# A GRU whose recurrent products take the kept part and the new part of the state separately

## What was changed

The new state is z*h + (1-z)*new. Instead of multiplying the gate weights with the finished state, the kernel multiplies them with the kept part `held` = z*h and with the new part `part` = (1-z)*new, each split into an fp16 high and low value. The products of the kept part (eight in a step) stand at the end of a step, those of the new part at the start of the next one. The fp32 state is still formed, by an addition, for the element-wise products and for the output.

```diff
# TensorE
+            def held_part(w, ps):
+                for hi_lo in (held_hi, held_lo):
+                    for weight in (w_lo, w_hi):
+                        pe.matmul(ps, weight[:, w, :], hi_lo[:, :], start=False, stop=False, skip_group_check=True)
...
-                        hi, lo = (c_hi[:, :], c_lo[:, :]) if start else (hg_hi[:, :, 1], hg_lo[:, :])
+                        hi, lo = (c_hi[:, :], c_lo[:, :]) if start else (part_hi[:, :], part_lo[:, :])
                         four(gate(0, odd)[:, cols], 1, hi, lo,
-                             nothing if start else lambda: pe.wait_ge(g_h16, n),
-                             nothing if start else lambda: pe.wait_ge(g_hlo, n), g_rmm)
+                             nothing if start else lambda: pe.wait_ge(g_b16, n),
+                             nothing if start else lambda: pe.wait_ge(g_blo, n), g_rmm)
                         four(gate(1, odd)[:, cols], 2, hi, lo, nothing, nothing, g_zmm)
...
                     if j == 7 and rnn is True and not (isinstance(k, int) and k == NCH - 1):
                         pe.wait_ge(r_h16, CT * k + CT)
                         rnn_in(k + 1, odd)
+                    if gru and not (isinstance(c3, int) and c3 == NCH - 1 and j == CT - 1):
+                        at = slice(B * j + B, B * j + 2 * B) if j < CT - 1 else slice(0, B)
+                        pe.wait_ge(g_zlo, n + 1)
+                        for w in (1, 0):
+                            pe.wait_ge(g_hs if w == 0 else g_oz, n + 1)
+                            held_part(w + 1, gate(w, odd if j < CT - 1 else par)[:, at])
...
# ScalarE
-                        act.activation(keep[:, :, 1], gate(1, odd)[:, cols], ACT.Sigmoid,
+                        act.activation(keep[:, :], gate(1, odd)[:, cols], ACT.Sigmoid,
                                        scale=-1.0).then_inc(g_oz, 1)
...
-                        act.activation(add[:, :, 0], gate(2, odd)[:, cols], ACT.Tanh).then_inc(g_hs, 1)
+                        act.activation(fresh[:, :], gate(2, odd)[:, cols], ACT.Tanh).then_inc(g_hs, 1)
...
# VectorE
                         dve.wait_ge(g_zs, n + 1)
-                        dve.tensor_tensor(add[:, :, 1], g_z[:, :], before, ALU.mult).then_inc(g_zhs, 1)
+                        dve.tensor_tensor(held_hi[:, :], g_z[:, :], before, ALU.mult)
+                        dve.tensor_tensor(held[:, :], g_z[:, :], before, ALU.mult).then_inc(g_zhs, 1)
...
-                    if gru and rnn:
+                    if gru:
                         dve.wait_ge(g_zhs, n + 1)
-                    if rnn:
+                        dve.tensor_tensor(held_lo[:, :], held[:, :], held_hi[:, :], ALU.subtract).then_inc(g_zlo, 1)
+                    if rnn and not gru:
                         rnn_rest(k, par, j)
...
                     if gru:
-                        h_new = hg[:, odd, j, :, :].rearrange("p b s -> p (b s)")
-                        keep_, add_ = (v[:, :, :].rearrange("p b s -> p (b s)") for v in (keep, add))
-                        if not rnn:
-                            dve.wait_ge(g_zhs, n + 1)
                         dve.wait_ge(g_hs, n + 1)
-                        dve.tensor_tensor_scan(hg_hi[:, :, :].rearrange("p b s -> p (b s)"), keep_, add_, 0.0,
-                                               ALU.mult, ALU.add).then_inc(g_h16, 1)
-                        dve.tensor_tensor_scan(h_new, keep_, add_, 0.0, ALU.mult, ALU.add).then_inc(g_h, 1)
+                        dve.tensor_tensor(part_hi[:, :], keep[:, :], fresh[:, :], ALU.mult).then_inc(g_b16, 1)
+                        dve.tensor_tensor(part[:, :], keep[:, :], fresh[:, :], ALU.mult).then_inc(g_b, 1)
+                        dve.wait_ge(g_b, n + 1)
+                        dve.tensor_tensor(part_lo[:, :], part[:, :], part_hi[:, :], ALU.subtract).then_inc(g_blo, 1)
+                        dve.tensor_tensor(hg[:, odd, j, :], held[:, :], part[:, :], ALU.add).then_inc(g_h, 1)
                         dve.wait_ge(g_h, n + 1)
-                        dve.tensor_tensor(hg_lo[:, :], hg[:, odd, j, :, 1], hg_hi[:, :, 1],
-                                          ALU.subtract).then_inc(g_hlo, 1)
+                        if rnn:
+                            rnn_rest(k, par, j)
```

More of the change, by code:

```diff
@@ L174, in build @@
         g_z = sb("g_z", [128, B])
-        keep = sb("keep", [128, B, 2])
-        add = sb("add", [128, B, 2])
+        keep = sb("keep", [128, B])
+        fresh = sb("fresh", [128, B])
+        part = sb("part", [128, B])
+        part_hi = sb("part_hi", [128, B], F16)
+        part_lo = sb("part_lo", [128, B], F16)
+        held = sb("held", [128, B])
+        held_hi = sb("held_hi", [128, B], F16)
+        held_lo = sb("held_lo", [128, B], F16)
         rh = sb("rh", [128, B])
@@ L179, in build @@
         rh_lo = sb("rh_lo", [128, B], F16)
-        hg = sb("hg", [128, 2, CT, B, 2])
-        hg_hi = sb("hg_hi", [128, B, 2], F16)
-        hg_lo = sb("hg_lo", [128, B], F16)
+        hg = sb("hg", [128, 2, CT, B])
         y_g = sb("y_g", [128, 2 * CH])
@@ L212, in build @@
              "u_mm", "u_cp", "s_init", "s_m", "s_red", "s_next", "y_mm", "x_1", "v_inv", "v_out"))
-        (g_rmm, g_zmm, g_cmm, g_rs, g_zs, g_oz, g_hs, g_rh16, g_rh, g_rlo, g_zhs, g_h16, g_h, g_hlo) = (
+        (g_rmm, g_zmm, g_cmm, g_rs, g_zs, g_oz, g_hs, g_rh16, g_rh, g_rlo, g_zhs, g_zlo, g_b16, g_b, g_blo, g_h) = (
             sem(n) for n in ("g_rmm", "g_zmm", "g_cmm", "g_rs", "g_zs", "g_oz", "g_hs", "g_rh16", "g_rh", "g_rlo",
-                             "g_zhs", "g_h16", "g_h", "g_hlo"))
+                             "g_zhs", "g_zlo", "g_b16", "g_b", "g_blo", "g_h"))
         (y_pe, y_cp, i_mm, i_cp, q_re, q_mm, q_x, o_mm, g_acc, stored) = (sem(n) for n in (
@@ L285, in _ @@
             pool.memset(g_out[:, :, :, :], 0.0).then_inc(zeros_set, 1)
-            pool.memset(keep[:, :, :], 0.0).then_inc(zeros_set, 1)
             def split_recurrent(step):
@@ L390, in _ @@
             run_ticks(pool, tick)
-        ZEROS = 7
+        ZEROS = 6
         def cond_psum(g):
@@ L770, in tick @@
                         pe.wait_ge(g_h, CT * c4 + CT)
-                        pe.matmul(bank[6][:, CH * par:CH * par + CH], w_q[:, :], hg[:, par, :, :, 1],
+                        pe.matmul(bank[6][:, CH * par:CH * par + CH], w_q[:, :], hg[:, par, :, :],
                                   start=True, stop=True).then_inc(y_pe, 1)
@@ L1342, in tick @@
                         start = isinstance(c3, int) and c3 == 0 and j == 0
-                        before = cond[:, :] if start else hg[:, odd, j - 1, :, 1] if j else hg[:, par, CT - 1, :, 1]
+                        before = cond[:, :] if start else hg[:, odd, j - 1, :] if j else hg[:, par, CT - 1, :]
                         dve.wait_ge(g_rs, n + 1)
```

## What the kernel has to compute

```python
def step(H, xs):
    xz, xr, xh = xs
    Z = sigmoid(xz + H @ Whz.T + bhz)
    R = sigmoid(xr + H @ Whr.T + bhr)
    H_tilda = tanh(xh + R * H @ Whh.T + bhh)
    H_new = Z * H + (1.0 - Z) * H_tilda
    Y = H_new @ Whq.T + bhq
    return (H_new, Y)
```

## The kernel as it stood

| what | before |
|---|---|
| time, median of 3 | 480.75 us |
| the profiled execution: time / span | 480.92 us / 479.1 us |
| TensorE (products) busy | 400.3 us, 84% |
| VectorE busy | 318.8 us, 67% |
| ScalarE busy | 242.6 us, 51% |
| GpSimd busy | 192.3 us, 40% |
| chain that ended last | TensorE 42%, VectorE 25%, GpSimd 11%, issue 9%, ScalarE 5% |
| granted TensorE clock | mean 0.676; about 0.9 in the first 15 of 40 slices, 0.5 in nearly all of the rest |

### One profiled run, no edit

The page is one execution under the profiler, slowest core; times in us unless marked ns, Lnnn a source line. Parts: engine busy times, 40 slices in busy tenths (PEclk is TensorE's granted clock), DMA queues, the critical chain, the costliest instruction groups (busy, mean ns, idle before and its releaser), DMA issues.

```text
span 479.1 us, 13169 instructions
## 1 busy us (share of the span) xinstructions
PE 400.3 (84%) x4306; PEld 308.8 (64%) x4306; DVE 318.8 (67%) x1547; ACT 242.6 (51%) x1202; POOL 192.3 (40%) x498
## 2 busy tenths in 40 slices
PE   5657878788989997989899999999999999887643
PEld 4456756666644456678678777777777778676432
DVE  4535565686422547677887888888888878786654
ACT  2613433333245564555666666666666666553434
POOL 3156656666500334425525524524524525524000
PEclk9979999999899996555555555555555555555555
DMA  7311111111100000000000000000000000000000
GB/s 208 81 24 25 20 18 20 22 18 21 18 0 1 0 1 3 1 2 3 2 0 3 1 2 14 2 2 12 0 0 11 0 0 12 3 2 11 2 0 33
DMA packets 26997, 7.16 MB, mean 15 GB/s; under 512 B 21208, under 2 KB 26272, under 8 KB 26944
## 3 DMA queue, kind: packets, MB, share of 16 engines
q1 hardware_dynamic: 26368, 6.29, 5.9%
q10 hardware_dynamic: 576, 0.21, 0.2%
HBM read 4.38 MB, written 2.10 MB: 14 GB/s over the span
## 4 chain that ended last, share of the span: by engine, by line
PE 42%; DVE 25%; POOL 11%; issue 9%; ACT 5%; SPq 5%; DMA 2%; POOLq 0%; DVEq 0%
PE psum L678 8%; PE psum L658 5%; PE psum L649 5%; PE psum L551 4%; POOL m L358 4%; DVE hg_hi L1383 3%; DVE hg_lo L1387 3%; PE psum L592 3%; POOL s_hist L361 3%; POOL s_w L364 3%; ACT add L948 2%; PE psum L581 2%; PE psum L760 2%; DVE hg L1385 2%; PE psum L659 2%
## 5 line engine op out<-in xcount | busy, mean ns | idle before, releaser
L928 ACT ACTIVATE g_r<-psum 128x16 f32<-128x16 f32 x128 | 23.7, 185 | 71.9 <-PE psum L659 71.0
L372 POOL TENSOR_TENSOR fac_a<-root,inv_a 128x64 f32<-128x64 f32 x16 | 5.1, 320 | 136.3 <-DVE inv_a L1292 136.3
L655 PE MATMUL psum<-hg_hi,w_lo 128*128 128x16 f16 x254 | 46.0, 188 | 8.7 <-DVE hg_hi L1383 8.6
L315 POOL TENSOR_TENSOR kbd<-kv,kmask 128x1024 f32<-128x1024 f32 x16 | 30.8, 1926 | 46.0 <-DMA v_c<-v_dram 30.0
L658 PE MATMUL psum<-hg_lo,w_lo 128*128 128x16 f16 x254 | 37.9, 183 | 12.4 <-DVE hg_lo L1387 5.8
L948 ACT ACTIVATE add<-psum 128x16 f32<-128x16 f32 x128 | 23.8, 186 | 44.5 <-PE psum L659 43.0
L655 PEld LDWEIGHTS psum<-hg_hi,w_lo 128*128 128x128 f16 x254 | 29.4, 116 | 25.3 <-DVE hg_hi L1383 23.7
L1383 DVE TENSOR_TENSOR_SCAN hg_hi<-keep,add 128x32 f16<-128x32 f32 x128 | 30.2, 236 | 21.8 <-ACT add L948 18.5
L937 ACT ACTIVATE h_rnn<-psum,b_rnn 128x16 f32<-128x16 f32 x128 | 35.8, 279 | 16.2 <-PE psum L659 16.1
L656 PE MATMUL psum<-hg_hi,w_hi 128*128 128x16 f16 x254 | 42.5, 174 | 0.0
L649 PE MATMUL psum<-x_all,w_gx 128*128 128x128 f32 (+1 forms) x96 | 36.2, 482 | 5.9 <-DVE x_all L1359 5.9
(11 more groups left out here) (216 smaller groups left out, 1408.3 us busy)
## 6 DMA issues: line engine op xcount, KB each, us to landing
v_c<-v_dram SPq DMA_DIRECT2D x128, 8.0 KB, 1.7
v_dram<-kv SPq DMA_DIRECT2D x16, 64.0 KB, 1.6
out_t<-x_all SPq DMA_DIRECT2D x8, 128.0 KB, 1.9
x_all<-in_x SPq DMA_DIRECT2D x3, 256.0 KB, 5.2
w_ff<-in_w_ff SPq DMA_DIRECT2D x1, 512.0 KB, 7.5
w_rec<-in_w_rec SPq DMA_DIRECT2D x1, 256.0 KB, 5.7
w_qkv<-in_w_qkv SPq DMA_DIRECT2D x1, 192.0 KB, 2.6
x_all<-in_x SPq DMA_DIRECT2D x1, 192.0 KB, 3.9
```

The source lines that it names most:

```text
L655: pe.matmul(ps, w_lo[:, w, :], hi, start=False, stop=False, skip_group_check=True)
```

## Timing with the edit

New time over old: 1.0211, so slower.

The changed kernel takes 490.72 us (489.64 to 494.63, four runs) against 481.12 us for the kernel before in the same comparison: a ratio of 1.0211, 95% interval 1.0153 to 1.027, so it is slower by about 2%. The profiled execution took 490.95 us with a span of 489.0 us (480.92 and 479.1 before); the mean granted TensorE clock is 0.676, as before.

The account below looks back on a forecast made before the run. The prediction took each GRU tick to be bound by GpSimd's scan from step 7 to step 3 of the next, then by a full TensorE. It summed 480.75 + 6.7 + 1.6 - 2.6 = 486.4 us, range 479.0 to 491.5.

Parts of the forecast that it names:

- TensorE's term: Eight added products per step on TensorE push the chain behind the fillers of steps 3 and 4: 0.42 us a tick, 6.7 us.
- VectorE's term: Three more VectorE operations per step and r_lo behind the new state: 0.1 us a tick before VectorE's own fillers, 1.6 us.
- The gain of 0.08 us: Plain products replace interleaved scans after the tanh, 0.08 us per step, counting in about two steps of a tick: 2.6 us.
- The terms add up: Over the GRU's 16 ticks, both costs and the gain sum onto the kernel before: 480.75 + 6.7 + 1.6 - 2.6 = 486.4 us.
- The rival: Kept products fall into TensorE's idle time, all 128 steps gain 0.08 us: 470.5 us; chance of over 0.3% faster 0.17.

## Looking back

### Why the prediction had the direction and TensorE's term right and VectorE's term wrong

A tick is eight steps of the GRU; six of its 16 ticks run in a hardware loop. "Step 4 to 5" is the distance between the starts of the product of reset gate and state on VectorE in these two steps.

The kernel was forecast at 486.4 us and took 490.72 us, in the range of 479.0 to 491.5, if close to its end, and slower, as expected; the loss was forecast at 5.7 us and is 9.6. Its main cause: the eight products of the kept part on TensorE, together with the RNN's low half r_lo, which was moved behind the new state and VectorE's wait for it. Without the products and with r_lo ahead of the wait, the kernel took 480.96 us against 481.31 us for the kernel before, a ratio of 1.0001 (0.9986 to 1.0016). That kernel still has VectorE's three additional operations per step and the shorter way from the tanh to the next products; what these cost and gain comes to nothing in sum.

- *TensorE: eight products per step push the chain behind the fillers of steps 3 and 4 and hide elsewhere, 6.7 us.* This held, in its places and, once r_lo is out of the way, in its size. With r_lo ahead of the wait in both kernels, leaving out the products took the time from 487.47 to 480.96 us, 6.5 us; the intervals of the two kernels leave some 4 to 8 us. In the loop's ticks step 4 to 5 fell from 2.85 to 2.50 us and step 3 to 4 from 2.35 to 2.27; no other step changed by more than 0.04 us. With r_lo left behind the wait, leaving out the products gave 4.2 us, nearly all from step 4 to 5.
- *VectorE: three more operations and a later r_lo, 1.6 us.* This is the step that failed, the term that was sized too small. By the forecast's other terms the kernel without the kept products would take 479.8 us; it took 486.5 us. With r_lo only set ahead of the wait for the new state, by a swap of two lines, the changed kernel took 487.47 us, 3.3 us less; in the kernel without the products the same swap gave 5.5 us (486.5 to 480.96). The two operations that form the kept part's halves, added alone to the kernel before, cost 2.3 us (483.57 against 481.31). The forecast counted operations and priced neither the wait in front of r_lo nor what stands behind it: VectorE's fillers on one side, the RNN's products and TensorE's fillers on the other. In five of the eight steps of a loop's tick (1, 2, 3, 6 and 7) TensorE's first product with r_lo started 0.17 to 0.19 us after the product ahead of it, against 0.03 us in the kernel before and, but for one step, with the swap. Steps 1, 2, 6 and 7 grew there by 0.22 to 0.35 us each, and the swap gave back 0.11 to 0.16 of it.
- *The gain of 0.08 us counts only in about two steps of a tick, 2.6 us, as GpSimd's scan sets the pace in the others.* The gain was measured at its size: 0.52 us from the new part to its first low product, against 0.61 from the scan. It is plainly left in one step, 5 to 6 (2.09 to 2.00 us), about 1.4 us in 16 ticks; what it is worth in all was not measured by itself. And GpSimd's scan does not set the pace in the changed kernel: its share of the chain of waits fell from 11% to 1%. So step 3 to 4 was not longer than before (2.43 us against 2.50), in spite of the products there: the longer steps ahead of it give the scan time to end before TensorE needs it.
- *The terms add up.* They seem not to. The two undone alone gave 4.2 and 3.3 us, both together 9.8. In whole times the 2.3 us between are within the noise of kernels measured four times; the distances of the steps, each from one execution, point the same way: a loop's tick gave back 0.25 us without the products, 0.58 with r_lo ahead of the wait, and 1.03 with both. That fits TensorE and VectorE ending close to each other in some steps, so that one relieved leaves the other in the way.
- *The rival, in which the products fall into TensorE's idle time, all 128 steps gain and the kernel ends at 470.5 us,* fell. The products cost nothing in six of eight steps, but behind the fillers of steps 3 and 4 they cost 6.5 us. And even without them and with r_lo ahead of the wait the kernel took 480.96 us and not 470.5.

What stays open: the experiment that left the kept part's halves out on VectorE, with TensorE's products kept, took 507.9 us, with 10.3 us in which VectorE stood still in the loop and 6.9 us more that are not explained. So the price of these two operations in the changed kernel itself was not measured. If they cost there the 2.3 us that they cost in the kernel before, the gain is some 2.6 us, as forecast; that is an estimate, from 483.57, 481.31 and 480.96 us.

### What to carry to other kernels

Splitting a product so that one part can be done early pays only if the engine that does it is idle at that point in its program order; ask what fillers stand around it, and follow the chain through a whole period of the pipeline, not through the one step that gets shorter. When an operation is moved behind a wait, price the wait and everything that is queued behind it on both engines, not the operation. And undo suspects in pairs as well as alone: the kept products gave 4.2 us alone and 6.5 us once r_lo was out of the way. What the chain of waits shows is no price: it had these products in six of eight steps, and leaving them out shortened two.

### What the runs showed of the hardware

- A wait between two of VectorE's 16-column operations costs about as much as the operation next to it. Timeline of VectorE in the changed kernel, in a tick outside the hardware loop:

```profile
273.43 0.17 DVE L1397 TENSOR_TENSOR part_hi<-keep,fresh 128x16 f16<-128x16 f32 x1 [0.15 <-ACT fresh L964]
273.52 0.17 DVE L1398 TENSOR_TENSOR part<-keep,fresh 128x16 f32<-128x16 f32 x1
273.72 0.17 DVE L1400 TENSOR_TENSOR part_lo<-part,part_hi 128x16 f16<-128x16 f32 x1
273.82 0.17 DVE L1401 TENSOR_TENSOR hg<-held,part 128x16 f32<-128x16 f32 x1
274.02 0.17 DVE L1333 TENSOR_TENSOR r_lo<-h_rnn,r_hi 128x16 f16<-128x16 f32 x1
```

  Without a wait the next one starts 0.09 or 0.10 us later (part behind part_hi, hg behind part_lo), with a wait for the operation in front 0.20 us (part_lo, r_lo), and in the loop, where a register operation for r_lo's next wait stands on the queue, r_lo started 0.29 us behind hg (328.31 to 328.60); with the wait for hg set behind r_lo, and the register operation still there, 0.08 us (328.54 to 328.62). The Trainium skill, page "VectorE: DVE Perf Modes", section "The DRAIN you can't avoid", states that a semaphore behind each of several chained copies cost nothing extra. In this kernel's short operations it did, and the swap of r_lo with the wait, 3.3 us with the same operations, is the measurement that decides here.
- In one kernel, which differed in two VectorE operations per step, VectorE stood for 2 to 3 us four times, in two pairs where the hardware loop starts over, with nothing that the profile shows it to wait for. The DMA view shows three transfers of instructions from 331 to 336.5 us, around the first pair, and three from 376.5 to 383 us, around the second. The changed kernel's stretch from 325 to 332 us, where its own loop starts over, shows none. That the engine waited for its instructions fits, but was not tested.
